# Receptance and keys of channel mix as seven block products each

## What was changed

Each of the two products is cut into 2x2 blocks (features, and tokens or output features) and done as seven block products with sums of blocks (Strassen's scheme in Winograd's form). A block product is 12 matmuls of 256 columns and fills one bank. The block sums of the weights are made once, by GpSimd, at the end of attention; those of the mixed tokens are made each step, by GpSimd for receptance and VectorE for keys. Product 1 is copied from PSUM by ScalarE; products are accumulated in three banks, and VectorE joins what is left with five additions for each of the two. Squares and the normalisation move to ScalarE, the high parts of keys too; the shifted operand of the mix is read from PSUM instead of a copy. The weights of channel mix get their own SBUF tensors. The core of the diff (`w_hi`, `w_lo` and `m_hi`, `m_lo` of `r` and `k` hold seven blocks each; `mix_both(s, c)` is the two mixes of chunk c, `k_part_lo` and `r_part_lo` are one subtraction each, `product` is as before but waits for all four tanh):

```diff
+            def receptance_sums():
+
+                quarter, out = mix_quarters("r"), mix_sums["r"]
+                pool.wait_ge(mix_in["r"], DMA_INC)
+                pool.wait_ge(st_psum, H * (B - 1))
+                for i, a, b in ((1, quarter(0, 1), quarter(0, 0)), (3, quarter(1, 1), quarter(0, 1)),
+                                (2, quarter(1, 1), out[:, 1, :, :]), (0, quarter(1, 0), out[:, 2, :, :])):
+                    if i in (2, 0):
+                        pool.wait_ge(mix_summed, 1 if i == 2 else 3)
+                    nc.gpsimd.tensor_tensor(out[:, i, :, :], a, b, ALU.subtract).then_inc(mix_summed, 1)
...
+        R_PARTS = ((1, quarter("r", 0, 0)), (2, quarter("r", 1, 0)), (4, quarter("r", 1, 1)), (7, sums["r"][:, 0, :, :]),
+                   (5, quarter("r", 0, 1)), (6, sums["r"][:, 1, :, :]), (3, sums["r"][:, 2, :, :]))
+        K_PARTS = ((1, quarter("k", 0, 0)), (2, quarter("k", 1, 0)), (3, quarter("k", 1, 1)), (7, sums["k"][:, 0, :, :]),
+                   (6, sums["k"][:, 1, :, :]), (5, quarter("k", 0, 1)), (4, sums["k"][:, 2, :, :]))
+        PARTS = {"r": R_PARTS, "k": K_PARTS}
+        PRODUCTS = (1, 6, 2, 7, 5, 4, 3)
+
+        C12_FIRST, C22_FIRST, C22_DONE, C21_DONE, C12_DONE = 1, 2, 3, 4, 5
+        BLOCKS = ((0, 0), (1, 1), (1, 0), (0, 1))
...
+            def r_sum(s, i):
+
+                if i == 0:
+                    pool.wait_ge(r_mixed, C * (s + 1))
+                if i >= 2:
+                    pool.wait_ge(r_summed, 4 * s + i)
+                part = sums["r"]
+                out, a, b, op = ((part[:, 0, :, :], quarter("r", 0, 0), quarter("r", 0, 1), ALU.subtract),
+                                 (quarter("r", 0, 1), quarter("r", 0, 1), quarter("r", 1, 1), ALU.add),
+                                 (part[:, 1, :, :], quarter("r", 0, 1), quarter("r", 0, 0), ALU.subtract),
+                                 (part[:, 2, :, :], quarter("r", 1, 0), part[:, 1, :, :], ALU.subtract))[i]
+                nc.gpsimd.tensor_tensor(out, a, b, op).then_inc(r_summed, 1)
...
+            def copy_keys(s):
+                act.wait_ge(k_psum, 7 * s + after(1))
+                nc.scalar.activation(first[:, :, :], halves(k_bank[0]), ACT.Copy).then_inc(k_copied, 1)
+
+            def relu_first(s, n):
+                act.wait_ge(k_psum, 7 * s + after(2))
+                act.wait_ge(k_lo, 7 * s + 7)
+                nc.scalar.activation(hidden_block(kact, 0), halves(k_bank[0]), ACT.Relu).then_inc(relu_ready, 1)
...
+            def square(s, i):
+                act.wait_ge(relu_ready, C * s + i + 1)
+                k = hidden_block(kact, i)
+                nc.scalar.activation(k, k, ACT.Square).then_inc(square_ready, 1)
...
+            def normalise(s, n, j):
+                if j == 0:
+                    act.wait_ge(centre_ready, s + 1)
+                    if n > 0:
+                        act.wait_ge(xt_psum, C * s)
+                        act.wait_ge(r_lo, 7 * s)
+                nc.scalar.activation(xn[:, j, :], x_sb[n % 2][j][:, :], ACT.Identity, bias=centre[:, j:j + 1],
+                                     scale=rstd[:, j:j + 1]).then_inc(xn_ready, 1)
...
+            def r_part_hi(s, n, i):
+
+                product, part = R_PARTS[i]
+                if i == 0:
+                    act.wait_ge(r_mixed, C * (s + 1))
+                    if n > 0:
+                        act.wait_ge(r_psum, 7 * s)
+                if i >= 3:
+                    act.wait_ge(r_summed, 4 * s + i - 2)
+                nc.scalar.activation(m_hi["r"][:, product - 1, :, :], part, ACT.Copy).then_inc(r_hi, 1)
+
+            def k_part_hi(s, n, i):
+
+                product, part = K_PARTS[i]
+                act.wait_ge(k_mixed, C * s + (2 if i == 0 else C))
+                if n > 0 and i == 0:
+                    act.wait_ge(k_psum, 7 * s)
+                if i >= 3:
+                    act.wait_ge(k_summed, 4 * s + i - 2)
+                nc.scalar.activation(m_hi["k"][:, product - 1, :, :], part, ACT.Copy).then_inc(k_hi, 1)
 
             def step(s, n):
                 if has(n):
-                    for c in range(C):
-                        relu(s, n, c)
-                        if c >= 1:
-                            square_hi(s, n, c - 1)
-                for c in range(C):
-                    if has(n):
-                        tanh(s, n, c)
-                        if c == 0:
-                            square_hi(s, n, C - 1)
-                    if has(n + 1):
-                        transposed(s + 1, n + 1, c)
+                    copy_keys(s)
+                    r_part_hi(s, n, 3)
+                    relu_first(s, n)
+                    r_part_hi(s, n, 4)
+                    square(s, 0)
+                    r_part_hi(s, n, 5)
+                    square_hi(s, n, 0)
+                    relu(s, 1, C22_DONE)
+                    r_part_hi(s, n, 6)
+                    square(s, 1)
+                    relu(s, 2, C21_DONE)
+                    square_hi(s, n, 1)
+                    square(s, 2)
+                    relu(s, 3, C12_DONE)
+                    copy_receptance(s)
+                    square(s, 3)
                 if has(n + 1):
-                    for c in range(C):
-                        mixed_hi(s + 1, n + 1, c)
+                    for j in range(T):
+                        normalise(s + 1, n + 1, j)
+                if has(n):
+                    square_hi(s, n, 2)
+                    square_hi(s, n, 3)
+                    tanh_first(s, n)
+                if has(n + 1):
+                    transposed(s + 1, n + 1, 0)
+                if has(n):
+                    tanh(s, 1, 1, C22_DONE)
+                if has(n + 1):
+                    transposed(s + 1, n + 1, 1)
+                if has(n):
+                    tanh(s, 1, 0, C21_DONE)
+                if has(n + 1):
+                    k_part_hi(s + 1, n + 1, 0)
+                    transposed(s + 1, n + 1, 2)
+                if has(n):
+                    tanh(s, 0, 1, C12_DONE)
+                if has(n + 1):
+                    transposed(s + 1, n + 1, 3)
+                    for i in range(1, 7):
+                        k_part_hi(s + 1, n + 1, i)
+                    for i in range(3):
+                        r_part_hi(s + 1, n + 1, i)
...
+            def k_sum(s, i):
+
+                if i == 0:
+                    dve.wait_ge(k_mixed, C * (s + 1))
+                if i in (1, 3):
+                    dve.wait_ge(k_summed, 4 * s + (1 if i == 1 else 2))
+                part = sums["k"]
+                out, a, b, op = ((part[:, 0, :, :], quarter("k", 1, 1), quarter("k", 0, 1), ALU.subtract),
+                                 (part[:, 1, :, :], part[:, 0, :, :], quarter("k", 0, 0), ALU.add),
+                                 (quarter("k", 0, 1), quarter("k", 0, 1), quarter("k", 0, 0), ALU.subtract),
+                                 (part[:, 2, :, :], quarter("k", 1, 0), part[:, 1, :, :], ALU.subtract))[i]
+                nc.vector.tensor_tensor(out, a, b, op).then_inc(k_summed, 1)
+
+            def k_part_lo(s, i):
+                product, part = K_PARTS[i]
+                dve.wait_ge(k_hi, 7 * s + i + 1)
+                nc.vector.tensor_tensor(m_lo["k"][:, product - 1, :, :], part,
+                                        m_hi["k"][:, product - 1, :, :].bitcast(F32), ALU.subtract).then_inc(k_lo, 1)
+
+            def r_part_lo(s, i):
+                product, part = R_PARTS[i]
+                dve.wait_ge(r_hi, 7 * s + i + 1)
+                nc.vector.tensor_tensor(m_lo["r"][:, product - 1, :, :], part,
+                                        m_hi["r"][:, product - 1, :, :].bitcast(F32), ALU.subtract).then_inc(r_lo, 1)
+
+            def join(out, part, bank, done):
+                nc.vector.tensor_tensor(out, part, halves(bank), ALU.add).then_inc(done, 1)
+
+            def keys_join(s, i):
+
+                dve.wait_ge(k_psum, 7 * s + after((6, 7, 5, 4, 3)[i]))
+                if i == 0:
+                    dve.wait_ge(k_copied, s + 1)
+                    dve.wait_ge(k_lo, 7 * s + 7)
+                c12, c22, c21 = (hidden_block(kact, BLOCKS.index(at)) for at in ((0, 1), (1, 1), (1, 0)))
+                if i == 2:
+                    dve.wait_ge(k_joined, 5 * s + C22_FIRST)
+                out, part, bank = ((c12, first[:, :, :], 1), (c22, first[:, :, :], 1), (c22, c22, 2),
+                                   (c21, first[:, :, :], 1), (c12, c12, 2))[i]
+                join(out, part, k_bank[bank], k_joined)
...
             def step(s, n):
+                if has(n):
+                    for i in range(3):
+                        r_part_lo(s, i)
+                    keys_join(s, 0)
                 if has(n + 1):
-                    statistics(s + 1, n + 1)
+                    statistics(s + 1, n + 1, 0)
+                    statistics(s + 1, n + 1, 1)
+                if has(n):
+                    r_part_lo(s, 3)
+                    keys_join(s, 1)
```

(199 more changed lines are left out.)

216 lines of the change are left out of this document (112 added, 104 removed).

## The computation

```python
# x, ctx: (64, 256, 512) float32; all weights 512 x 512
x = x + tanh(g_xattn) * attention(layernorm(x), ctx, ctx)      # 16 heads of 32
# channel mix, on y = layernorm(x):
y_prev = concatenate([zeros(B, 1, C), y[:, :-1, :]], axis=1)
xr = mu_r * y + (1 - mu_r) * y_prev
xk = mu_k * y + (1 - mu_k) * y_prev
r  = sigmoid(xr @ W_r.T)
k  = square(relu(xk @ W_k.T))
x = x + tanh(g_ffn) * r * (k @ W_v.T)
```

## The kernel as it stood

| | |
|---|---|
| time, median of 3 | 3606.56 us (3605.16 to 3606.97) |
| profiled execution | 3602.97 us, span 3601.0 us |
| PE busy | 3476.2 us (97%) |
| DVE busy | 2640.7 us (73%) |
| ACT busy | 2385.3 us (66%) |
| POOL busy | 2061.1 us (57%) |
| 2600 to 3000 us (channel mix): PE, DVE, ACT, POOL busy | 395.97, 267.80, 176.17, 130.67 us |

### Profiler output for the unedited kernel

The page is one execution under the profiler, slowest core; times in us unless marked ns, Lnnn a source line. Parts: engine busy times, 40 slices in busy tenths (PEclk is TensorE's granted clock), DMA queues, the critical chain, the costliest instruction groups (busy, mean ns, idle before and its releaser), DMA issues. The chain is left out here.

```text
span 3601.0 us, 84335 instructions
## 1 busy us (share of the span) xinstructions
PE 3476.2 (97%) x27796; PEld 2878.3 (80%) x27796; DVE 2640.7 (73%) x5834; ACT 2385.3 (66%) x4170; POOL 2061.1 (57%) x1830
## 2 busy tenths in 40 slices
PE   5999999999999999999999999978999999999999
PEld 4788888888888888888888888857777777777777
DVE  6787878787877777787878787757666666666664
ACT  3778788777787877778778777764444444444443
POOL 3676777777676767677777767662333333333333
PEclk9999999999999999999999999988999999999999
DMA  4544353444444444435354444331111111111111
GB/s 131 134 120 143 112 146 117 142 120 137 124 136 122 133 130 126 137 117 146 112 144 119 141 118 139 108 108 49 57 60 57 61 56 62 55 63 53 64 52 47
DMA packets 412454, 377.84 MB, mean 105 GB/s; under 512 B 31857, under 2 KB 326897, under 8 KB 412402
## 3 DMA queue, kind: packets, MB, share of 16 engines
q1 hardware_dynamic: 412402, 377.16, 35.0%
HBM read 242.30 MB, written 134.22 MB: 105 GB/s over the span
## 5 line engine op out<-in xcount | busy, mean ns | idle before, releaser
L398 POOL TENSOR_TENSOR probs_lo<-probs,probs_hi 128x512 f16<-128x512 f32 x1024 | 1182.5, 1163 | 587.7 <-ACT probs L457 587.5
L450 ACT ACTIVATE probs_hi<-bank,exp_scale 128x512 f16<-128x512 f32 x1024 | 702.8, 686 | 242.3 <-PE bank L863 229.2
L457 ACT ACTIVATE probs<-bank,exp_scale 128x512 f32<-128x512 f32 x1024 | 705.3, 689 | 85.7 <-POOL probs_lo L398 85.7
L763 DVE TENSOR_REDUCE row_max<-bank 128x2 f32<-128x512 f32 x1024 | 665.5, 682 | 9.0 <-PE bank L904 8.7
L1226 POOL TENSOR_TENSOR tanh_r<-tanh_r,y_sb 128x512 f32<-128x512 f32 x128 | 201.8, 1585 | 598.3 <-DVE tanh_r L1345 594.0
L904 PE MATMUL bank<-k_stack,q_stack 96*128 96x256 f16 x2048 | 397.6, 276 | 8.4 <-DVE row_max L763 6.0
L863 PE MATMUL bank<-q_stack,k_stack 97*128 97x256 f16 x2048 | 394.2, 273 | 2.4 <-DMA q_stack<-max_row 1.5
L885 PE MATMUL bank<-v_sb,probs_hi 128*128 128x65 f16 x2048 | 319.8, 196 | 44.8 <-POOL probs_lo L398 36.7
L1237 ACT ACTIVATE kact<-bank 128x512 f32<-128x512 f32 x128 | 76.6, 598 | 415.6 <-PE bank L1395 415.6
L885 PEld LDWEIGHTS bank<-v_sb,probs_hi 128*128 128x128 f16 x2048 | 196.9, 96 | 179.3 <-issue 77.4
L934 PE MATMUL bank<-ctx_hi,wk_hi 128*128 128x256 f32 x1024 | 311.6, 304 | 10.9 <-POOL ctx_lo L407 10.9
(11 more groups left out here) (166 smaller groups left out, 10711.9 us busy)
## 6 DMA issues: line engine op xcount, KB each, us to landing
k_stack<-parts_dram SPq DMA_DIRECT2D x384, 128.0 KB, 2.8
q_stack<-parts_dram SPq DMA_DIRECT2D x384, 128.0 KB, 2.8
ctx_raw<-in_ctx_t SPq DMA_DIRECT2D x64, 512.0 KB, 4.2
x_sb<-in_x SPq DMA_DIRECT2D x128, 256.0 KB, 3.1
parts_dram<-parts_k SPq DMA_DIRECT2D x128, 256.0 KB, 2.9
parts_dram<-parts_q SPq DMA_DIRECT2D x128, 256.0 KB, 2.5
res<-in_x SPq DMA_DIRECT2D x128, 256.0 KB, 2.8
x_dram<-res SPq DMA_DIRECT2D x128, 256.0 KB, 2.8
```

The lines of the kernel that those rows point to most:

```text
L398: nc.gpsimd.tensor_tensor(probs_lo[u % HALVES][:, :, :], probs[u % 2][:, :, :], probs_hi[u % HALVES][:, :, :], ALU.subtract).then_inc(prob ...
L450: nc.scalar.activation(probs_hi[u % HALVES][:, :, :].rearrange("p a t -> p (a t)"), st_bank[u % 2][:, :], ACT.Exp, scale=exp_scale[:, n % ...
L457: nc.scalar.activation(probs[u % 2][:, :, :].rearrange("p a t -> p (a t)"), st_bank[u % 2][:, :], ACT.Exp, scale=exp_scale[:, n % 2:n % 2 ...
L763: nc.vector.tensor_reduce(row_max[:, u, :], s_bank[u % 2][:, :].rearrange("p (j t) -> p j t", j=T), AX.X, ALU.max).then_inc(max_ready, 1)
```

## A guess before measuring

TensorE was taken to bound channel mix: 2.8 us saved against 5.4 us of stall made a step about 38.3 us, 77 us in all, taken as 70, plus some 5 us before channel mix: 3680 us, range 3590 to 3750.

## On the chip

The edit cost 7.8% of the run time.

The changed kernel takes 3886.3 us (median of 4 runs, 3884.29 to 3887.68) against 3606.37 us for the kernel before: a ratio of 1.0776, 95% interval 1.0758 to 1.0795. The profiled span is 3884.9 us, before 3601.0 us.

The account below looks back on a forecast made before the run.

Parts of the forecast that it names:

- What bounds the step: Channel mix: TensorE bounds it, at 35.9 us a step; block products save 2.8 us a step, 90 us in all.
- The price of a matmul: TensorE in channel mix: a 512-column matmul starts every 0.234 us, a 256-column one every 0.117 us, weight loads included.
- The waits, from VectorE at 0.6 us an instruction: Channel mix: following one step at 0.6 us per VectorE instruction gives three TensorE stalls, 5.4 us a step.
- The count of about 48 instructions: VectorE in a channel mix step: about 48 large instructions, about 30 us back to back, still under 33.
- keys product 6: Keys in channel mix: this product waits about 1.4 us for the low parts after the four sums.
- keys product 7: Keys: waits about 2 us; its join stands behind product 3 of the values and three receptance low parts.
- receptance behind the first mix: Receptance product 3 waits about 2 us, its join standing behind the mix of the first transposed chunk.
- the forecast's own terms (35.9 - 2.8 + 5.4): Channel mix step: 35.9 us before, 2.8 us saved, 5.4 us of stall; the prediction wrote about 38.3 us.
- The forecast's 5 us for the way into channel mix: Before channel mix: larger weight splits and the sums add some 5 us, an estimate.

## Afterwards

### Why the prediction was wrong on the size

It forecast slower, 3680 us with a range up to 3750; the kernel takes 3886 us.

- **What bounds the step.** The prediction had TensorE bound channel mix and the block products save 2.8 us of it a step. The price of a matmul held: at full clock 256 columns start every 0.12 us after as before, half of the 0.234 us for 512. That the saving is more than eaten by waits held too.
- **The waits, from VectorE at 0.6 us an instruction.** This is the step that failed. The count of about 48 instructions and the order were right, and so were the places of the waits: keys product 6 behind low parts, keys product 7 behind its join, receptance behind the first mix, where two products share the wait. Their sizes were not: 1.4 us forecast for product 6 and 2.0 us measured, 2 and 3.8 us for product 7; only receptance, 2 and 1.9 us, held. For a subtraction of two SBUF tiles 0.6 us holds only where it does not begin beside one of GpSimd's additions; in the changed kernel it then takes 1.3 to 1.8 us. The additions (four residuals, which come one behind each output product, and four new sums right after) fall on the chain to the first keys join. With GpSimd's additions cut to one column, the step was 38.8 us, where 38.3 us had been forecast, and the whole kernel took 3709 us, inside the range. That nearness is in part luck: the forecast's own terms (35.9 - 2.8 + 5.4) give 38.5 us, and the waits were 4.8 us a step there and not 5.4.
- **The main cause of the outcome is therefore GpSimd's reading of SBUF in its additions: it holds up VectorE's two-input subtractions, on the path to the first keys join.** With the additions cut the kernel shed 177 of its 280 us of slowdown; with GpSimd kept busy nearly as long by fills that read next to nothing (12.9 us a step, in the changed kernel 13.6 us) it still shed 156 us. Fills that wrote as many bytes as the additions shed only 40 us, though the subtractions were quick beside them too (0.68 to 0.73 us): such a fill takes 1.80 us, and GpSimd, busy 169 us of 400, was then late itself. The Trainium skill's page "SBUF — State Buffer", section "Who interferes with whom", says that a VectorE instruction with two SBUF inputs contends with a GpSimd instruction that reads SBUF, and not with one that only writes it. The runs agree on both halves: three subtractions took 4.02 us beside additions and 1.89 us without them, and the low parts took 0.68 us in the mean beside the shorter fills.
- **It could have been read beforehand.** The kernel before has the same effect off its path, where TensorE waits for none of these low parts: one of its receptance low parts took 1.19 us beside GpSimd's additions, and their mean was 810 ns against 693 ns for the low parts of keys. The prediction took the quick ones. DVE's row, POOL's, and the group from 2700 to 3300 us (busy, mean ns):

```profile
2802.80 1.19 DVE L1339 TENSOR_TENSOR mr_lo<-mixed_r,mr_hi 128x512 fp32r<-128x512 f32 x1
2801.77 5.19 POOL L1226 TENSOR_TENSOR tanh_r<-tanh_r,y_sb 128x512 f32<-128x512 f32 x3 [17.43 <-DVE tanh_r L1345]
L1339 DVE TENSOR_TENSOR mr_lo<-mixed_r,mr_hi 128x512 fp32r<-128x512 f32 x64 | 51.9, 810 | 0.0
```

- **The clock was left out.** The forecast put nothing for it. In the changed kernel about 30 matmuls a step start every 0.213 us, at 1.2 GHz, which is 2.9 us of matmul time; in the step looked at, the clock fell between waits of 2.35 and 3.42 us. The Trainium skill's page "TensorE: Matmul & The Clock Gate", section "What's actually happening", has the idle array at half clock until activity lifts it. The trace agrees, with 0.213 against 0.12 us. Alone the fall costs little: matmuls that nothing needs, put into the waits, held the clock at 1.00 and won 20 us, as VectorE's chain set the time anyway. But it hides what a relief of VectorE would bring: with GpSimd's four receptance sums of a step alone cut to one column the kernel won 14 us, with the clock held too 75 us.
- **What remains.** With GpSimd's additions cut the kernel still took 106 us more than the kernel before (3709.45 less 3603.73). Cutting VectorE's 14 low parts of a step as well took about 81 us of that away, so most of it is VectorE's own work in its order, as forecast in kind. That kernel took 3628.6 us, a step of 36.1 us, in which receptance products wait 1.9 us for joins that stand behind low parts of the squares and the first mix, and these behind ScalarE: most of what the block products save, these joins take back. The forecast's 5 us for the way into channel mix was an estimate without a row behind it and too small: in the changed kernel the first keys start 16 us later.

The 177 us divide as follows, with the clock taken first: 20 us came back when TensorE was kept busy, and another 157 us, 4.9 us a step, lie between that kernel (3866.66 us) and the one with the additions cut (3709.45 us), both at a granted clock of 1.00. These 4.9 us are just what the slow subtractions lose. Taken in another order the shares differ, as the 14 us for the sums at the low clock show. That the receptance waits hang on ScalarE was read from the waits, not tested.

### What to carry to other kernels

The block scheme traded matmul time for elementwise work, and that moved the load to VectorE. An instruction's price there must be taken from rows in which GpSimd adds tiles of SBUF at the same time, if it will. Before moving a sum to GpSimd "because it is idle", look at which two-input VectorE instructions will run beside it, and whether they lie ahead of a join. When two losses run side by side (a slow chain and a slow clock), relieving one alone can show little (14 and 20 us here, of 75), so a null result of one experiment does not clear its suspect.

### What was not expected of the hardware

- Both sides pay for the contention: GpSimd's additions that began while one of VectorE's two-input subtractions ran took 1.61 to 1.72 us, those that did not 1.28 to 1.30 us.
- The loss looks like waiting for a turn and not like a slower rate: in the changed kernel the slowed subtractions end some 0.55 us behind the end of an addition, and three of them that meet two additions in full lose 2 x 1.07 us.
- Cutting GpSimd's sums won 14 us and holding TensorE's clock won 20 us; both together won 75 us.
- In steps with waits of 2.35 and 3.42 us TensorE's clock fell to 1.2 GHz; in steps with waits of 1.3 and 1.6 us at the same places, with GpSimd's additions cut, it stayed at 2.4 GHz (window clock 0.92 and 1.00). With the clock up as well the step got 5.6 us shorter, though the waits themselves got only 2.9 us shorter (7.7 to 4.8 us).
